# A new order of blocks, new queue lags and one running rotation of PSUM pairs in an attention-and-FFN kernel

## The chip, the cores and the metric

One core of one Trainium2 chip runs the whole program. The metric is the device time of one execution in microseconds (us). Engines: PE multiplies matrices, DVE, ACT and POOL work elementwise, SP issues most of the transfers.

## The reference

The input x has 16 batches of 1024 tokens with 256 features (fp32). Each batch goes through a single-head attention and then a gated FFN, each inside its own norm and residual:

```python
x = x + _layernorm(_L0_attn_ref(_layernorm(x), W_qkv, b_qkv))   # scores 1024 x 1024, softmax, V
x = x + _layernorm(_L0_ffn_ref(_layernorm(x), w_gate, w_up, w_down))  # silu(gate) * up, hidden 768
```

The weights of the FFN are integers times 1/127.

## The kernel before

All matmuls are fp16. Each fp32 operand is split in two fp16 halves, high (h) and low (l), and a product is the sum of two or three matmuls. So most values pass through the same three steps: ACT writes the high half (Ph, xh, yh, zTh, oTh, hTh), an engine subtracts it from the value and writes the low half (Pl, xl, yl, zTl, oTl, hTl), and where the tile must be transposed SP issues a DMA transpose of each half (PT, xT, yT).

The work is cut into blocks, each a run of matmuls on PE with the work of the other engines behind it. With b for the batch of a period:

- z0, z1 (`zproj`): z = A x for batch b + 2, half g; 12 matmuls of 512 columns; writes a pair of PSUM banks. zTh on ACT and zw on DVE free the pair.
- s0 to s7 (`score`): 128 rows of scores for batch b + 1; 12 matmuls of 512 columns. Even blocks write banks 0 and 1, odd ones banks 2 and 3. DVE takes the maximum (line 313), ACT the exp (line 318), which frees both banks, then Ph, Pl and the transposes. In the start they are called a0 to a7 for batch 0, and z is c (batch 0) and b (batch 1).
- p0 to p3, P0 to P3 (`attend`): attention times x of batch b for query half 0 (p) and 1 (P); 12 matmuls of 512 columns; banks 6 and 7, freed by oTh (ACT) and oTl (DVE, line 357).
- y0, y1 (`value`): times V, norm, residual, next norm; 24 matmuls of 256 columns; banks 4 and 5. Behind it stand, one after the other, four line 378 and two groups of statistics on DVE, rs2 on POOL, x1 and statistics on DVE, rs3 on POOL, yn and yh on ACT, yl on POOL, and the transposes yT.
- g0 to g5, G0 to G5 (`gate_up`): one of six chunks of gate and up for half 0 (g) and 1 (G); 8 matmuls of 512 columns, all on yT of that half; a pair of banks. ACT's silu frees the first, DVE's h (line 440) the second; then hTh on ACT and hTl. The silu also waits for the hTl of three chunks before.
- d0 to d3 (`down`), e0 to e3 at the end: 24 matmuls of 256 columns; bank 4 or 5; statistics (dstat) on DVE, rs4 on POOL, ft on ACT, which frees the bank, the sum on POOL and the store. d2 and d3 are of the batch before.

`zproj` and `gate_up` take their pair from `next_pair`, which goes round (6, 7), (0, 1), (2, 3). Before a block's first matmul into a bank PE waits for all that still read it (`take`, `free`).

The order of PE's blocks is written out by hand in three lists: ORDER0 for the first period, ORDER for 13 more (b = 1 to 13), ORDER_END for the last two batches (a + is the later batch). The names r, x, X, n, m, M, q, w start loads, norms of the input, splits and the FFN's weights.

The order on the other engines comes from a planner. Each block is a generator that yields a label before each later step. WHEN (and FIRST, for the first 26 slots) gives a label a lag in slots and a rank; one block is one slot, and "-0" is a slot with none:

```python
(later.setdefault(clock[0] + lag, []) if lag else due).append((rank, clock[1], gen))
...
while due:
    first = min(due, key=lambda s: s[0:2])
    due.remove(first)
    follow(first[2])
if gen is not None:
    follow(gen)
```

So a step with lag 0 is put on its engine's queue at the head of the next slot, ahead of what that slot's own block asks for, and the lowest rank goes first. Each engine works its queue strictly in this order. DVE_PL and DVE_HL name the blocks whose Pl and hTl are put on DVE; the others are on POOL.

Of the kernel before, what the change touches and what calls it, by code (L numbers as in the profile page):

```python
# [6 lines left out]
B, N, D, F = 16, 1024, 256, 768  # L7
# [13 lines left out]


ORDER = (
    "-0 d1 d0 s0 p2 p0 p3 p1 s1 r0 s2 y0 P2 s3 P3 s4 P0 P1 s5 x0 s6 y1 s7 g0 g1 z0 d2 g2 g3 g4 "
    "d3 z1 g5 G0 G1 G2 n0 G3 G4 G5")
ORDER0 = (
    "c0 a0 c1 m0 a1 M0 a2 w0 a3 a4 a5 b0 -0 a6 p0 a7 p2 b1 s0 p1 p3 s1 P2 q0 y0 s2 P0 s3 P3 P1 "
    "s4 x0 y1 s5 s6 s7 z0 g0 g1 z1 g2 g3 g4 g5 G0 n0 G1 G2 G3 G4 -0 G5")
ORDER_END = (
# [15 lines left out]
}  # L45
FIRST = {
# [8 lines left out]
    ("out", 1): (2, 60), ("y", 1): (0, 94), ("ystat", 1): (0, 63), ("exp", 0): (0, 99), "Pl": (0, 87),  # L55
# [34 lines left out]
def sandwich(nc, x_d, wqkv_d, b_d, wg_d, wu_d, wd_d, out_d):  # L90
# [8 lines left out]
    with ctx:  # L99
# [170 lines left out]

        def zproj(b, g):
            k, ms = b % 2, []
            bank = next_pair(b - 2) if b > 1 else 4
            zp = [ps[:, bank + dj, :] for dj in range(2)]
            for dj in range(2):
                ms.append(put("pe", lambda e, dj=dj, **_: mm3(e, cols(zp[dj]), [
                    (Ah[:, di, dj * 128:(dj + 1) * 128], Al[:, di, dj * 128:(dj + 1) * 128],
                     xTh[k][:, 4 * g:4 * g + 4, di, :], xTl[k][:, 4 * g:4 * g + 4, di, :]) for di in range(2)]),
                              [*A_ok, tok("xT", b, g), *take(bank + dj)], "t_z"))
            yield "zh", g  # L280
            hs, ws, sg = [], [], tok("S", b - 1, 4 * g + 3)
            for dj in range(2):
                hs.append(put("act", lambda e, dj=dj: e.activation(
                    zTh[:, dj, g * 512:(g + 1) * 512], zp[dj], ACT.Identity, bias=cb[:, dj:dj + 1], scale=ZS),
                    [ms[dj], bias_ok, sg], "a_z"))
            yield "zw", g
            for dj in range(2):
                ws.append(put("dve", lambda e, dj=dj: e.tensor_scalar(
                    zw[:, dj, :], zp[dj], scalar1=ZS, scalar2=cb[:, dj:dj + 1], op0=ALU.mult, op1=ALU.add),
                    [ms[dj], hs[dj], tok("zl", 2 * b + g - 1, dj)], "v_zw"))  # L290
                free[bank + dj] = (hs[dj], ws[dj])
            yield "zl", g
            for dj in range(2):
# [462 lines left out]
```

How the kernel before makes its waits and increments, by code:

```python
    def play(self, handle, sems, part, seen, *args):  # L79
        for fn, waits, sig, step in part:
            for name, value in waits:
                if seen.get(name, 0) < value:
                    handle.wait_ge(sems[name], value)
                    seen[name] = value
            inst = fn(handle, *args)
            if sig is not None:
                inst.then_inc(sems[sig], step)
# [608 lines left out]
        @block.sync  # L696
        def _(e):
            q.play(e, sems, q.ops["sp"], {})
            for s in range(4):
                e.wait_ge(sems[f"d_out{s}"], q.count[f"d_out{s}"])
# [13 lines left out]
        @block.tensor  # L714
# [1 line left out]
            def run(part, seen, three):  # L716
                for fn, waits, sig, step in part:
                    for name, value in waits:
                        if seen.get(name, 0) < value:
                            e.wait_ge(sems[name], value)
                            seen[name] = value
                    inst = fn(e, three=three)
                    if sig is not None:
                        inst.then_inc(sems[sig], step)
            seen = {}
            run(q.ops["pe"][:last["split"]], seen, None)
            for name, value in (last["flag"], last["w0"], last["w1"], last["w2"]):
                e.wait_ge(sems[name], value)
            wide = e.value_load(flag[0:1, 0:1], min_val=0, max_val=128)
            with e.If(wide == 0):
                run(q.ops["pe"][last["split"]:], dict(seen), False)
```

## Time and profile before

| | us |
|---|---|
| runs shown, median of 3 (lowest, highest) | 1406.64 (1406.63, 1407.9) |
| the profiled execution | 1406.63 |
| its span, first to last instruction | 1404.8 |
| PE busy | 1352.4 (96%) |
| DVE, ACT, POOL busy | 863.3, 899.1, 909.8 |
| granted clock of PE, mean | 0.99 |

The span is the time from the first to the last instruction on the core; the execution has 1.8 us around it. A busy share says how much of the span an engine had work in, and not whether it was at its peak: matmuls overlap, and a row's duration is longer than the distance to the next row. A release after "<-" is what ended an idle time of the engine. L196 is a helper that records every matmul, so blocks are told apart by their tiles (S<-xTh,zTh is a score, S<-xTh,Ah a zproj, S<-yTh,Gh a gate_up, S<-Wh,hTh a down, S<-Vh,oTh a value).

### The profile page before, as it was taken

How to read it: one execution, taken by the hardware profiler on the slowest of the kernel's cores; microseconds unless marked ns; L12 is line 12 of the kernel's file. 1: busy time of each engine (PE TensorE's matmuls, PEld its weight loads, DVE VectorE, ACT ScalarE, POOL GpSimd, SP SyncE). 2: the span in 40 equal slices, each digit the busy share in tenths (PEclk: the TensorE clock that was granted, in tenths of full speed). 3: DMA queues.
4: the chain of work that ended last, by engine and by line, in shares of the span. 5: the costliest groups of instructions: out<-in, count | busy, mean ns of one | idle time of the engine just before them, and what ended most of it. 6: DMA issues, size and time to landing. Idle time of an engine off the chain costs nothing.

```text
span 1404.8 us, 21948 instructions
## 1 busy us (share of the span) xinstructions
PE 1352.4 (96%) x7332; PEld 719.7 (51%) x7332; DVE 863.3 (61%) x2048; ACT 899.1 (64%) x1381; POOL 909.8 (65%) x1042
## 2 busy tenths in 40 slices
PE   6799999999999999999999999999999999998977
PEld 3344555555555545555554555555555554554544
DVE  4677575675656756565665756657565675746454
ACT  3668566675757667576666856667585766746534
POOL 1658568485766848577585866848576684845545
PEclk8999999999999999999999999999999999999999
DMA  6798272654927456382844737375482745535311
GB/s 187 148 178 162 70 139 71 144 119 98 158 71 126 98 120 136 98 144 58 145 105 106 150 89 131 75 136 127 97 159 58 138 91 125 108 90 91 83 35 43
DMA packets 437173, 158.27 MB, mean 113 GB/s; under 512 B 418113, under 2 KB 420417, under 8 KB 437058
## 3 DMA queue, kind: packets, MB, share of 16 engines
q1 hardware_dynamic: 436272, 156.03, 53.8%
q8 instruction: 61, 1.00, 0.3%
q10 hardware_dynamic: 786, 0.79, 0.2%
q14 instruction: 54, 0.44, 0.1%
HBM read 36.70 MB, written 16.78 MB: 38 GB/s over the span
## 4 chain that ended last, share of the span: by engine, by line
PE 82%; DVE 7%; issue 3%; ACT 2%; SPq 2%; POOL 2%; DMA 1%; POOLq 0%; ACTq 0%; DVEq 0%
PE S L196 82%; DVE st L214 2%; DVE mxs L313 1%; DVE S L378 1%; DMA yTl<-yl 1%; SPq L336 1%; POOL rs L205 1%; ACT P L318 1%; DVE mv L217 1%; DMA hTh<-in_L_attn_W_qkv 1%; DVE am L506 0%; SPq L257 0%; ACT yn L404 0%; DVE X L392 0%; SPq L413 0%
## 5 line engine op out<-in xcount | busy, mean ns | idle before, releaser
L326 POOL TENSOR_TENSOR Pl<-P,Ph 128x1024 f16<-128x1024 f32 x112 | 239.0, 2135 | 195.7 <-ACT Ph L324 119.9
L318 ACT ACTIVATE P<-S,nmx,sc 128x1024 f32<-128x1024 f32 x128 | 154.1, 1204 | 197.0 <-DVE nmx L315 196.8
L313 DVE TENSOR_REDUCE mxs<-S 128x1 f32<-128x1024 f32 x128 | 156.1, 1220 | 140.3 <-PE S L196 140.3
L440 DVE SCALAR_TENSOR_TENSOR hf<-S,sc,hf 128x512 f32<-128x512 f32 x192 | 142.1, 747 | 149.7 <-ACT hf L436 126.7
L196 PE MATMUL S<-xTh,zTh 128*128 128x512 f16 x512 | 195.3, 381 | 14.5 <-ACT P L318 8.7
L196 PE MATMUL S<-xTh,zTl 128*128 128x512 f16 x512 | 195.3, 381 | 0.0
L196 PE MATMUL S<-xTl,zTh 128*128 128x512 f16 x512 | 195.2, 381 | 0.0
L196 PE MATMUL S<-PTh,xh 128*128 128x512 f16 x512 | 194.0, 379 | 0.2 <-DVE oTl L357 0.2
L196 PE MATMUL S<-PTl,xh 128*128 128x512 f16 x512 | 194.0, 379 | 0.0
L196 PE MATMUL S<-PTh,xl 128*128 128x512 f16 x512 | 194.0, 379 | 0.0
L196 PE MATMUL S<-Wh,hTh 128*128 128x256 f16 x768 | 170.4, 273 | 1.9 <-DVE hTl L447 1.9
L196 PE MATMUL S<-Wh,hTl 128*128 128x256 f16 x768 | 170.4, 273 | 0.0
L436 ACT ACTIVATE hf<-S,sc 128x512 f32<-128x512 f32 x192 | 128.3, 683 | 64.3 <-POOL hTl L447 39.8
L196 PE MATMUL S<-yTh,Gh 128*128 128x512 f16 x384 | 146.6, 382 | 10.8 <-DMA yTl<-yl 7.4
L205 POOL TENSOR_TENSOR rs<-rs,mhalf 128x4 f32<-128x4 f32 (+1 forms) x160 | 145.2, 908 | 13.3
L196 PE MATMUL S<-yTl,Gh 128*128 128x512 f16 x384 | 146.3, 381 | 0.0
L196 PE MATMUL S<-yTh,Uh 128*128 128x512 f16 x384 | 146.1, 380 | 0.0
L196 PE MATMUL S<-yTl,Uh 128*128 128x512 f16 x384 | 146.0, 380 | 0.0
L447 POOL TENSOR_TENSOR hTl<-hf,hTh 128x512 f16<-128x512 f32 x96 | 123.9, 1291 | 31.5 <-ACT hTh L445 29.6
L324 ACT ACTIVATE Ph<-P 128x1024 f16<-128x1024 f32 x128 | 135.2, 1056 | 3.5
L445 ACT ACTIVATE hTh<-hf 128x512 f16<-128x512 f32 x192 | 120.3, 626 | 23.5 <-DVE hf L440 23.5
L474 ACT ACTIVATE ft<-S,c,rs 128x256 f32<-128x256 f32 x128 | 64.7, 557 | 84.6 <-POOL c L470 84.6
(108 smaller groups left out, 2476.1 us busy)
## 6 DMA issues: line engine op xcount, KB each, us to landing
xs<-in_L_attn_t SPq DMA_DIRECT2D x32, 512.0 KB, 5.3
X<-in_L_attn_t SPq DMA_DIRECT2D x32, 512.0 KB, 4.7
out_x<-X SPq DMA_DIRECT2D x64, 256.0 KB, 2.5
PTh<-Ph SPq DMA_TRANSPOSE x128, 3.3
PTl<-Pl SPq DMA_TRANSPOSE x128, 3.3
hTh<-in_L_attn_W_qkv ACTq DMA_DIRECT2D x1, 768.0 KB, 7.1
hTl<-in_L_ffn_w_gate SPq DMA_DIRECT2D x1, 768.0 KB, 7.3
hTh<-in_L_ffn_w_up SPq DMA_DIRECT2D x1, 768.0 KB, 9.1
```

The costliest lines, as they stand in the source:

```text
L196: done = pe.matmul(out, s, m, start=(start and i == 0), stop=(stop and i == len(terms) - 1))
L205: return put("pool", lambda e: e.tensor_tensor(out=rs, in0=rs, in1=mhalf[:, 0:rs.shape[1]], op=ALU.pow), [a, c_on], sig)
L214: got = [put("dve", lambda e, s=s, t=t: e.bn_stats(st[:, t, :], s), [w, a], "v_st") for s, t, w, a in zip(srcs, ts, waits, after)]
L313: x = put("dve", lambda e: e.tensor_reduce(mxs[:, c:c + 1], SB[k], axis=AX.X, op=ALU.max, negate=True), [m, tok("nmx", n - 4)], "v_max")
L318: p = put("act", lambda e: e.activation(P[:, pb, :], SB[k], ACT.Exp, bias=nmx[:, c:c + 1], scale=sS, accum_out=rsum[:, xb, i:i + 1]), [x, ...
L324: h = put("act", lambda e: e.activation(Ph[:, qb, :], P[:, pb, :], ACT.Copy), [p, tok("PTn", n - 3)], "a_ph")
L326: last["Pl", n] = l = put(lo_eng, lambda e: e.tensor_tensor(out=Pl[:, qb, :], in0=P[:, pb, :], in1=Ph[:, qb, :], op=ALU.subtract), [p, h, ...
L436: s = put("act", lambda e: e.activation(hf[:, r, :], ps[:, bank, :], ACT.Silu, scale=sc2[:, 3:4]), [cs[0], last["sc2"], tok("hl", n - 3)], ...
L440: p = put("dve", lambda e: e.scalar_tensor_tensor(out=hf[:, r, :], in0=ps[:, bank + 1, :], scalar=sc2[:, 4:5], in1=hf[:, r, :], op0=ALU.mu ...
L445: h = put("act", lambda e: e.activation(hTh[g][:, c, :], hf[:, r, :], ACT.Copy), [p, *was], "a_hh")
L447: l = put(eng, lambda e: e.tensor_tensor(out=hTl[g][:, c, :], in0=hf[:, r, :], in1=hTh[g][:, c, :], op=ALU.subtract), [p, h, *was], "v_hl" ...
L474: f = put("act", lambda e, t=t, out=out: e.activation(ft[:, t, :], out, ACT.Identity, bias=c4[:, 1, t:t + 1], scale=rs4[:, t:t + 1]), [m, ...
```

## The change

The three lists of blocks, the lags and ranks of WHEN and FIRST and the two lists of blocks with work on DVE get new values. `next_pair` no longer counts for each period but goes on through the whole program. No function computes anything else than before.

```diff
--- before.py
+++ after.py
@@ -21,44 +21,44 @@
 
 
 ORDER = (
-    "-0 d1 d0 s0 p2 p0 p3 p1 s1 r0 s2 y0 P2 s3 P3 s4 P0 P1 s5 x0 s6 y1 s7 g0 g1 z0 d2 g2 g3 g4 "
-    "d3 z1 g5 G0 G1 G2 n0 G3 G4 G5")
+    "d0 p0 p1 p2 s0 d1 s1 p3 s2 -0 P0 r0 y0 s3 s4 P2 P3 P1 s5 x0 s6 y1 s7 g0 z0 g1 d2 g2 g3 d3 "
+    "z1 g4 g5 G0 G1 G2 G3 G4 G5 n0")
 ORDER0 = (
-    "c0 a0 c1 m0 a1 M0 a2 w0 a3 a4 a5 b0 -0 a6 p0 a7 p2 b1 s0 p1 p3 s1 P2 q0 y0 s2 P0 s3 P3 P1 "
-    "s4 x0 y1 s5 s6 s7 z0 g0 g1 z1 g2 g3 g4 g5 G0 n0 G1 G2 G3 G4 -0 G5")
+    "c0 c1 a0 m0 a1 M0 a2 w0 a3 a4 a5 b0 p0 a6 a7 b1 p2 s0 s1 p3 p1 P2 P0 q0 y0 P1 s2 s3 P3 s4 "
+    "-0 y1 x0 s5 -0 s6 s7 g0 g1 z0 g2 z1 g3 g4 g5 G0 G1 G2 G3 G4 G5 n0")
 ORDER_END = (
-    "d0 p0 p2 s0 d2 p1 s1 r0 P0 p3 s2 y0 P2 s3 P1 s4 P3 d1 -0 s5 s6 y1 -0 g0 g1 g2 s7 g3 -0 d3 "
-    "g4 g5 G0 G1 G2 G3 r0+ d0+ G4 G5 p0+ d1+ p2+ d2+ -0 p3+ p1+ -0 P2+ y0+ -0 P0+ P3+ -0 P1+ -0 -0 y1+ -0 -0 "
-    "-0 g0+ g1+ g2+ -0 g3+ d3+ g4+ g5+ G0+ -0 G1+ G2+ -0 e1+ G3+ G4+ G5+ e0+ -0 e3+ e2+")
+    "d0 p0 p2 s0 s1 p1 p3 d2 P0 r0 s2 y0 s3 s4 P2 P3 d1 P1 -0 s5 y1 s6 g0 -0 g1 d3 s7 g2 g3 g4 "
+    "g5 G0 -0 G1 G2 G3 G4 d0+ G5 r0+ p0+ p2+ p3+ p1+ d2+ d1+ P0+ y0+ -0 -0 P1+ P2+ P3+ -0 -0 -0 y1+ -0 -0 -0 "
+    "g0+ g1+ g2+ -0 g3+ d3+ g4+ g5+ G0+ -0 -0 -0 G1+ G2+ G3+ G4+ G5+ e1+ e0+ -0 e3+ e2+")
 WHEN = {
-    "silu": (1, 19), "h": (0, 28), "hh": (1, 59), "hl": (1, 14), "PT": (1, 61), "PT wait": (1, 11), "wa": (3, 6),
-    "wp": (3, 93), "wt": (4, 61), "wx": (0, 51), "xstat": (4, 85), "xn": (4, 83), ("max", 0): (0, 85),
-    ("max", 1): (0, 9), ("exp", 0): (0, 99), ("exp", 1): (0, 97), ("Ph", 0): (1, 87), ("Ph", 1): (0, 50),
-    ("Pl", 0): (0, 34), ("Pl", 1): (2, 14), ("oh", 0): (1, 24), ("oh", 1): (1, 33), ("ol", 0): (0, 95),
-    ("ol", 1): (1, 70), ("y", 0): (0, 45), ("y", 1): (0, 11), ("ystat", 0): (1, 74), ("ystat", 1): (0, 69),
-    ("x1", 0): (1, 3), ("x1", 1): (2, 9), ("nb", 0): (4, 43), ("nb", 1): (2, 79), ("yn", 0): (1, 78),
-    ("yn", 1): (0, 59), ("yh", 0): (0, 36), ("yh", 1): (1, 13), ("yl", 0): (1, 76), ("yl", 1): (0, 44),
-    ("zh", 0): (1, 4), ("zh", 1): (0, 29), ("zw", 0): (0, 62), ("zw", 1): (0, 46), ("zl", 0): (2, 8),
-    ("zl", 1): (0, 89), ("dstat", 0): (0, 29), ("dstat", 1): (1, 11), ("c4", 0): (2, 6), ("c4", 1): (0, 15),
-    ("ft", 0): (2, 94), ("ft", 1): (3, 88), ("out", 0): (0, 95), ("out", 1): (2, 41), ("xh", 0): (0, 0),
-    ("xh", 1): (0, 97), ("xl", 0): (1, 63), ("xl", 1): (3, 98),
+    "silu": (1, 2), "h": (0, 72), "hh": (1, 11), "hl": (1, 55), "PT": (1, 13), "PT wait": (2, 69), "wa": (2, 38),
+    "wp": (4, 62), "wt": (4, 74), "wx": (2, 99), "xstat": (2, 8), "xn": (4, 28), ("max", 0): (0, 79),
+    ("max", 1): (0, 72), ("exp", 0): (0, 97), ("exp", 1): (0, 98), ("Ph", 0): (1, 96), ("Ph", 1): (0, 88),
+    ("Pl", 0): (0, 3), ("Pl", 1): (2, 53), ("oh", 0): (1, 66), ("oh", 1): (0, 68), ("ol", 0): (1, 85),
+    ("ol", 1): (1, 91), ("y", 0): (0, 96), ("y", 1): (0, 95), ("ystat", 0): (1, 1), ("ystat", 1): (0, 25),
+    ("x1", 0): (1, 79), ("x1", 1): (2, 9), ("nb", 0): (0, 86), ("nb", 1): (3, 89), ("yn", 0): (1, 89),
+    ("yn", 1): (0, 99), ("yh", 0): (0, 92), ("yh", 1): (0, 10), ("yl", 0): (1, 95), ("yl", 1): (1, 98),
+    ("zh", 0): (0, 59), ("zh", 1): (0, 31), ("zw", 0): (1, 34), ("zw", 1): (0, 57), ("zl", 0): (1, 22),
+    ("zl", 1): (2, 59), ("dstat", 0): (1, 7), ("dstat", 1): (0, 21), ("c4", 0): (3, 80), ("c4", 1): (3, 92),
+    ("ft", 0): (1, 72), ("ft", 1): (2, 36), ("out", 0): (1, 11), ("out", 1): (1, 78), ("xh", 0): (0, 44),
+    ("xh", 1): (0, 45), ("xl", 0): (1, 50), ("xl", 1): (3, 48),
 }
 FIRST = {
-    "xstat": (0, 34), ("x1", 0): (3, 52), "xn": (1, 63), ("xh", 1): (1, 85), ("xh", 0): (1, 6), ("zl", 0): (0, 97),
-    "wp": (4, 23), ("zl", 1): (1, 11), ("xl", 1): (2, 52), ("zh", 1): (2, 25), ("Pl", 0): (1, 55),
...
+    ("zw", 0): (0, 71), "xstat": (0, 48), ("x1", 0): (2, 20), ("exp", 1): (1, 85), ("Pl", 0): (0, 56),
+    ("exp", 0): (1, 85), ("ol", 0): (0, 66), ("yh", 0): (0, 60), "xn": (1, 24), ("out", 0): (2, 93), "wa": (0, 43),
+    ("xh", 1): (1, 29), "yn": (1, 21), ("oh", 1): (0, 86), "exp": (3, 30), ("out", 1): (0, 78), ("nb", 0): (3, 49),
...
+    "dstat": (4, 86), "silu": (1, 87), "PT wait": (2, 90),
 }
 FIRST_SLOTS = 26
-DVE_PL, DVE_HL = (4,), (1, 3, 5)
+DVE_PL, DVE_HL = (), (4, 5)
 
 
 class Queues:
@@ -178,11 +178,11 @@
             return got
 
 
-        turn = [0] * B
-
-        def next_pair(period):
-            turn[period] += 1
-            return (6, 0, 2)[(turn[period] - 1) % 3]
+        turn = []
+
+        def next_pair():
+            turn.append((6, 0, 2)[len(turn) % 3])
+            return turn[-1]
 
 
         def mm3(pe, out, pairs, start=True, stop=True):
@@ -270,7 +270,7 @@
 
         def zproj(b, g):
             k, ms = b % 2, []
-            bank = next_pair(b - 2) if b > 1 else 4
+            bank = next_pair() if b > 1 else 4
             zp = [ps[:, bank + dj, :] for dj in range(2)]
             for dj in range(2):
                 ms.append(put("pe", lambda e, dj=dj, **_: mm3(e, cols(zp[dj]), [
@@ -419,7 +419,7 @@
         def gate_up(b, g, c, eng):
             n = 12 * b + 6 * g + c
             r = n % 3
-            bank = next_pair(b)
+            bank = next_pair()
             if c:
                 behind("GU", b, g, c - 1)
             cs = []
```

## Rows read from the trace of the kernel before

**Rows 1.** The page, part 1: busy us, share of the span, instructions.
```profile
PE 1352.4 (96%) x7332; PEld 719.7 (51%) x7332; DVE 863.3 (61%) x2048; ACT 899.1 (64%) x1381; POOL 909.8 (65%) x1042
```
**Rows 2.** Start, middle, end: busy us by engine, granted clock, DMA share, GB/s.
```profile
0.00:145.18 145.18, 120.31 (x541) 56.74 (x542) 94.89 (x216) 91.69 (x134) 77.96 (x81) 0.94 0.80 163
145.18:1231.32 1086.14, 1082.55 (x5929) 578.82 (x5928) 682.49 (x1623) 724.52 (x1117) 745.07 (x845) 1.00 0.55 113
1231.32:1396.20 164.88, 149.46 (x865) 84.17 (x863) 84.93 (x207) 80.87 (x128) 81.45 (x109) 0.98 0.32 67
```
**Rows 3.** Timeline of PE: start us, duration, instruction, [idle before, its releaser].
```profile
145.18 0.27 PE L196 MATMUL S<-Wh,hTh 128*128 128x256 f16 x1
...
1196.91 0.38 PE L196 MATMUL S<-xTh,zTh 128*128 128x512 f16 x1
...
1199.50 0.38 PE L196 MATMUL S<-yTh,Gh 128*128 128x512 f16 x1
...
1203.36 0.38 PE L196 MATMUL S<-xTh,Ah 128*128 128x512 f16 x1 [0.23 <-ACT P L318]
...
1205.94 0.27 PE L196 MATMUL S<-Wh,hTh 128*128 128x256 f16 x1
1206.05 0.27 PE L196 MATMUL S<-Wh,hTl 128*128 128x256 f16 x1
...
1231.32 0.27 PE L196 MATMUL S<-Wh,hTh 128*128 128x256 f16 x1
```
**Rows 4.** Timelines of DVE and ACT around the same s7.
```profile
1197.12 1.67 DVE L378 SCALAR_TENSOR_TENSOR S<-S,rinv,bvb 128x256 f32<-128x256 f32 x4 [1.15 <-PE S L196]
...
1200.44 1.19 DVE L313 TENSOR_REDUCE mxs<-S 128x1 f32<-128x1024 f32 x1
...
1201.91 1.21 ACT L318 ACTIVATE P<-S,nmx,sc 128x1024 f32<-128x1024 f32 x1 [2.58 <-DVE nmx L315]
```
**Rows 5.** Groups of PE's instructions: zproj's first matmuls, with the idle time before them.
```profile
L196 PE MATMUL S<-xTh,Ah 128*128 128x512 f16 x128 | 49.7, 388 | 4.9 <-ACT P L318 3.0 <-ACT yn L591 1.9
```
**Rows 6.** The page, part 5: POOL's subtractions (busy us, mean ns of one).
```profile
L326 POOL TENSOR_TENSOR Pl<-P,Ph 128x1024 f16<-128x1024 f32 x112 | 239.0, 2135 | 195.7 <-ACT Ph L324 119.9
L447 POOL TENSOR_TENSOR hTl<-hf,hTh 128x512 f16<-128x512 f32 x96 | 123.9, 1291 | 31.5 <-ACT hTh L445 29.6
```
**Rows 7.** Timeline of POOL, the chain, and the transposes' landing (DMA view).
```profile
1214.82 2.13 POOL L410 TENSOR_TENSOR yl<-yn,yh 128x1024 f16<-128x1024 f32 x1
...
1216.98 3.93 DMA yTl<-yl
...
yTl<-yl SPq DMA_TRANSPOSE x32, 3.3
```
**Rows 8.** Windows after three idle times of PE; columns as in rows 2.
```profile
46.00:50.00 4.00, 1.12 (x3) 0.43 (x4) 2.71 (x5) 2.53 (x4) 0.03 (x1) 0.50 0.63 120
1290.00:1294.00 4.00, 1.61 (x7) 0.62 (x8) 3.80 (x11) 1.73 (x3) 1.78 (x3) 1.00 0.36 70
1356.00:1360.00 4.00, 1.97 (x5) 0.74 (x6) 3.39 (x12) 0.04 (x1) 0.94 (x3) 0.50 0.34 66
```
**Rows 9.** PE's waits (total us, times, longest) and the timeline of the last long one.
```profile
PE S L196 <- ACT P L318: 11.7, 16, 6.4
...
PE S L196 <- ACT hf L436: 5.6, 3, 2.7
...
1358.03 0.61 PE L196 MATMUL S<-yTh,Gh 128*128 128x512 f16 x1 [6.51 <-DMA yTl<-yl]
...
1363.76 0.38 PE L196 MATMUL S<-yTh,Gh 128*128 128x512 f16 x1
```
**Rows 10.** The start: the chain at 39.4, PE after y1, POOL's first yl.
```profile
39.42 4.98 DVE am L506 x3
...
107.65 0.38 PE L196 MATMUL S<-xTh,zTh 128*128 128x512 f16 x1
...
114.09 2.13 POOL L410 TENSOR_TENSOR yl<-yn,yh 128x1024 f16<-128x1024 f32 x1
```

More of the change, by code:

```diff
@@ L23 @@
 ORDER = (
-    "-0 d1 d0 s0 p2 p0 p3 p1 s1 r0 s2 y0 P2 s3 P3 s4 P0 P1 s5 x0 s6 y1 s7 g0 g1 z0 d2 g2 g3 g4 "
-    "d3 z1 g5 G0 G1 G2 n0 G3 G4 G5")
+    "d0 p0 p1 p2 s0 d1 s1 p3 s2 -0 P0 r0 y0 s3 s4 P2 P3 P1 s5 x0 s6 y1 s7 g0 z0 g1 d2 g2 g3 d3 "
+    "z1 g4 g5 G0 G1 G2 G3 G4 G5 n0")
 ORDER0 = (
-    "c0 a0 c1 m0 a1 M0 a2 w0 a3 a4 a5 b0 -0 a6 p0 a7 p2 b1 s0 p1 p3 s1 P2 q0 y0 s2 P0 s3 P3 P1 "
-    "s4 x0 y1 s5 s6 s7 z0 g0 g1 z1 g2 g3 g4 g5 G0 n0 G1 G2 G3 G4 -0 G5")
+    "c0 c1 a0 m0 a1 M0 a2 w0 a3 a4 a5 b0 p0 a6 a7 b1 p2 s0 s1 p3 p1 P2 P0 q0 y0 P1 s2 s3 P3 s4 "
+    "-0 y1 x0 s5 -0 s6 s7 g0 g1 z0 g2 z1 g3 g4 g5 G0 G1 G2 G3 G4 G5 n0")
 ORDER_END = (
[3 rows of a table removed]
[3 rows of a table added]
 WHEN = {
-    "silu": (1, 19), "h": (0, 28), "hh": (1, 59), "hl": (1, 14), "PT": (1, 61), "PT wait": (1, 11), "wa": (3, 6),
-    "wp": (3, 93), "wt": (4, 61), "wx": (0, 51), "xstat": (4, 85), "xn": (4, 83), ("max", 0): (0, 85),
-    ("max", 1): (0, 9), ("exp", 0): (0, 99), ("exp", 1): (0, 97), ("Ph", 0): (1, 87), ("Ph", 1): (0, 50),
[8 rows of a table removed]
+    "silu": (1, 2), "h": (0, 72), "hh": (1, 11), "hl": (1, 55), "PT": (1, 13), "PT wait": (2, 69), "wa": (2, 38),
+    "wp": (4, 62), "wt": (4, 74), "wx": (2, 99), "xstat": (2, 8), "xn": (4, 28), ("max", 0): (0, 79),
+    ("max", 1): (0, 72), ("exp", 0): (0, 97), ("exp", 1): (0, 98), ("Ph", 0): (1, 96), ("Ph", 1): (0, 88),
[8 rows of a table added]
 }
 FIRST = {
[8 rows of a table removed]
-    ("out", 1): (2, 60), ("y", 1): (0, 94), ("ystat", 1): (0, 63), ("exp", 0): (0, 99), "Pl": (0, 87),
[3 rows of a table removed]
[11 rows of a table added]
+    "dstat": (4, 86), "silu": (1, 87), "PT wait": (2, 90),
 }
 FIRST_SLOTS = 26
-DVE_PL, DVE_HL = (4,), (1, 3, 5)
+DVE_PL, DVE_HL = (), (4, 5)
 class Queues:
```

17 rows, old and new, of the table FIRST are left out of this document.

## The prediction, written before the changed kernel had run

> **What bounds the kernel now.** I read the busy shares first: PE is busy for 96% of the span [rows 1]. A busy PE need not be at its peak, so next I cut the span into start, middle and end [rows 2] and read PE's instructions at the seams [rows 3]. A score block (12 matmuls of 512 columns) starts at 1196.91 and the next block at 1199.50: 0.216 us for a matmul of 512 columns; one of 256 columns starts 0.11 us after another (0.109, by 24 of them). The 0.38 us that a row gives for one is its latency, not its share of the stream. A period (one ORDER) has 312 matmuls of 512 and 144 of 256 columns: 312 x 0.2158 + 144 x 0.109 = 83.05 us. The middle has 13 periods in 1086.14 us (145.18 to 1231.32), 83.55 each. So PE streams without a break except for 6.4 us in 13 periods (0.49 each); everything else (DVE, ACT, POOL at 61 to 65%) has room on average. The change removes no matmul, so the middle can win at most 6.4 us, and every new wait of PE there is paid in full, 13 times. PE's other idle time lies in the start (25 us) and the end (15 us before the last matmul) [rows 2].
>
> Then I asked what the 0.49 us are. In all 13 periods the block z0 (first matmul on xTh, Ah) waits for an ACT exp: 3.0 us in all [rows 5], 0.23 each in PE's idle time and 0.40 us from start to start (1203.36 instead of 1202.96) [rows 3]. The reason is a PSUM pair. s7 writes banks 2 and 3; its maximum on DVE (L313) and its exp on ACT (L318) must be done before anybody else writes there. In the order y1, s7, g0, g1, z0 the old rotation gives g0 the pair 6, g1 the pair 0 and z0 the pair 2. The exp ends at 1203.1 and PE starts at 1203.36, which is 3.86 us after the end of s7 at 1199.50. It takes that long because y1's four L378 and two groups of statistics stand ahead of the maximum on DVE: they start at 1197.12, the maximum only at 1200.44, the exp at 1201.91 [rows 4].
>
> **The change, part by part.** The number of instructions stays. What changes: the order of blocks on PE, the order of the four other queues, the engine of some subtractions, and the rotation of the pairs.
>
> *The rotation (next_pair).* A period takes 14 pairs (12 gate_up, 2 zproj). Before, each period began with pair 6. Now one list runs on, and since 14 mod 3 is 2, period b begins at place 2b mod 3. The new ORDER has y1 s7 g0 z0 g1. So three kinds of period follow each other:
> - b = 1, 4, 7, 10, 13: g0 takes pair 2, right behind s7. It waits the full 3.86 us.
> - b = 2, 5, 8, 11: g0 has pair 0, z0 has pair 2, one g0 (8 x 0.216 = 1.73) later: it waits 3.86 - 1.73 = 2.13 us.
> - b = 3, 6, 9, 12: g1 has pair 2, 1.73 + 2.59 = 4.32 us after s7: no wait.
>
> Is the 3.86 still right? Following the planner, y and ystat have lag 0 in both versions, so all of them are put into DVE's queue in the slot after y1, ahead of s7's maximum; ACT has exp and Ph of s6 and nothing that waits for a later block before exp of s7. Same value. Sum: 5 x 3.86 + 4 x 2.13 = 27.8 us.
>
> *POOL's share.* DVE_PL empties and DVE_HL shrinks to (4, 5): per period one Pl (2.135 us) and two hTl (1.29 us each) move to POOL [rows 6], +4.7 us on 57 of 83. POOL doesn't become the bound. But it is a queue with long dependent chains in it: y0 to g0 (value, norm, transposes) and y1 to G0. Only the kind of period without a bank wait is short of time there. For g0: yn now stands behind oTh of P1 and around an xh on ACT; oTh ends about 0.8 us after P1's end (0.2 until an engine starts on a block's result, as at 1197.12 [rows 4], and 0.6), then two halves of yn, xh, yh (4.2 us together), yl on POOL 2.1, queue 0.5, landing 3.3 [rows 7]: 11.0 us after P1, while g0 comes after 4 blocks, 10.4 us. Wait 0.6. For G0: before, yl ran at 1214.82 and landed at 1220.9 [rows 7], just as G0 started (there 0.3 us late). Now two zTl of hTl's shape (2 x 1.29 = 2.6 us [rows 6]) are put before yl on POOL, and G0 comes 0.4 us sooner because z0 doesn't wait. Statistics of g0's side are about 1 us earlier, so it is late by about 1 us. Together 1.6 us in each of 4 periods, 6.4 us; bounds 0 (either chain has the slack after all) and 3 us each. In the other kinds the bank wait of 2.1 to 3.9 us covers both.
>
> *oTl behind a score's maximum.* For y0 and y1 the last oTl is now behind max of s2 (of s5) on DVE. PE has two blocks (5.18 us) between; maximum and oTl are done 0.2 + 1.4 + 0.7 + 0.1 after the first of them (2.59): 4.99. Nothing; if 0.3 us are missing, 26 times, it is 8 us.
>
> *The middle:* 27.8 + 6.4 - 6.4 (the old waits) = +27.8 us.
>
> *The start (ORDER0, FIRST).* Before, PE stood 6.4 us before a4 [rows 9], because three maxima over the weights took 5.0 us of DVE from 39.42 on [rows 10] and a zTl and max(a2) stood behind them. The zTl is now ahead of them, and c1 fills the 2.9 us that a0 waits: about -3.5 us by the time of p0. Then PT of the late scores stands behind a weight's transposes on SP's queue, as before, but PE comes sooner: gives back 2. Then y0 of the first batch: yl(0, g0) stands behind rs2 of y1 on POOL, and now also behind xl (2.1 us). Before, y1 ended at 107.65 and yl started 6.4 us later [rows 10]; with its 2.1 us and 3.3 for the landing yT was there 11.9 us after y1, and the scores, their waits and z0 had kept PE busy until then. Now z0 is no longer ahead of g0: PE reaches g0 about 11.1 us after y1, yT lands about 14.9 after. Less what z0 and the silus hide later, +3.3. Sum +1.8; bounds -3 and +5.
>
> *The end (ORDER_END).* g0 on pair 0 right behind s6: 3.86 us. s7 no longer follows a gate_up on its own pair (before: 2.9 + 0.4), but g4 on pair 2 waits for exp(s7), 1.9, and g5 for a silu behind two table loads, 1.3. Old waits between y1 and the last scores: 6.2. The tail doesn't move: hTl of G5 stands behind dstat of the last but two down block on DVE in both. Sum +0.9; bounds -3 and +5.
>
> **Sum.** 27.8 + 1.8 + 0.9 = +30.5 us on the profiled execution's 1406.63 (span 1404.8 and 1.8 around it), which is also the median to 0.01 us: 1437 us. Bounds of this case: middle 21 to 36, start and end -6 to +10: 1422 to 1452, most of it 1425 to 1448.
>
> **Rivals.**
> - *The stalls also slow PE's clock.* In the trace the granted clock fell to 0.50 (1.2 GHz) after idle times of 6.4 and 6.5 us and stayed at 1.00 (2.4 GHz) through one of 2.7 us [rows 8, 9]. 3.86 lies between, nearer to the short one. At the first price (two gate_ups took 5.73 us from 1358.03 on instead of 3.46: 2.3 us) and six such waits it is +13.6: 1451 us.
>   The Trainium skill (TensorE: Matmul & The Clock Gate, HAM oscillation) warns that repeated idle gaps between bursts bring the half clock back each time; by that rule this rival is the likelier one, and the sum would be 1451. The trace agrees for the long gaps, with its 0.50.
> - *No bank wait, and the orders do what a planner wants: faster.* Place: exp(s7). If it were done within 1.7 us of s7's end instead of 3.86, the second kind would wait no more and the first 1.7 at most; if at once, neither, and the old 6.4 are won too. With -3 in the start and -3 in the end that is 1394 us. It decides from a readiness of about 2.1 us after s7 (5w + 4(w - 1.73) = 6.4 + 6). Against it: 13 of 13 rows show the wait, and y1's work is ahead on DVE in both orders.
> - *The bank waits exist but are mostly what the old waits were:* chains that wait on y and yT hide in them and start and end win. +2 or less: 1407 us. For it only that PE's order has 40 changes I followed.
> - *POOL late everywhere:* hTl of g0 to g3 in a row, silu waits for hl three chunks before, and PE for the silu's bank. POOL is busy in G for 4 x 1.2 of 10.4 us, plus out and zTl (5 us); I find it back in time for G3. If not, 1 us per period more: 1450 us.
>
> **Chances.** Bank waits as computed, clock at full: 0.60. With the slow clock 0.15, POOL or oTl late besides 0.10 (both slower). About unchanged 0.04 within, 0.02 slower. Faster 0.09. Slower by over 0.2% (2.8 us, about what a measurement here can tell) is 0.87, the same 0.04, faster 0.09. The range 1422 to 1453 leaves out the two rivals on the other side (0.15) and a few hundredths above.
>
> **What would show it.** PE's waits in the profile after: 5 waits of about 3.7 us before the first matmul of yTh, Gh and 4 of about 2.0 before the one of xTh, Ah, released by ACT L318; the period measured over three periods is 83.05 + (3.86 + 2.13 + 1.6)/3 = 85.6 us, in the pattern 86.9, 85.2, 84.7. A few waits for yTl at g0 and G0 in every third period only. The granted clock at 1.00 right after a 3.86 wait tells the first rival off. Wrong it would be if exp(s7) came out of DVE's queue sooner, or if a queue I took as in time held PE in every period.

## The result, and the profile after

The changed kernel takes **1442.88 us** (median; 1441.17 to 1443.31) against 1406.95 us (1406.63 to 1407.9) of the kernel before on the same chip: ratio 1.0252, 95% interval 1.0234 to 1.0270. It is slower, by 36 us; 1437 us were forecast, within 1422 to 1453. Its profiled execution has a span of 1440.9 us, 36.1 more than before.

The page's part 1 of the changed kernel answers to [rows 1]. PE has the same 7332 instructions and is busy 10.4 us longer; most of that is a slower clock in the middle, as the windows below show. DVE has 41 us less to do and POOL 57 us more, with no engine but PE above 67%.
```profile
PE 1362.8 (95%) x7332; PEld 721.9 (50%) x7332; DVE 822.2 (57%) x2000; ACT 903.6 (63%) x1381; POOL 966.6 (67%) x1090
```
The same cut into start, middle and end, at the same down blocks [rows 2]; columns are PE, PEld, DVE, ACT, POOL, granted clock, DMA share, GB/s.
```profile
0.00:143.95 143.95, 118.87 (x541) 56.31 (x542) 88.52 (x209) 92.20 (x134) 82.63 (x86) 0.96 0.79 165
143.95:1265.43 1121.48, 1092.22 (x5929) 580.82 (x5928) 652.99 (x1586) 728.67 (x1120) 792.74 (x885) 0.99 0.53 110
1265.43:1432.40 166.97, 151.46 (x865) 84.74 (x863) 79.71 (x201) 80.69 (x127) 87.09 (x114) 0.96 0.30 67
```
The start is 1.2 us shorter, the end 2.1 us longer, and the middle 35.3 us longer (1121.48 against 1086.14). The middle is the result. PE's waits (total us, times, longest):
```profile
PE S L196 <- ACT P L318: 34.1, 15, 3.7
PE S L196 <- DMA yTl<-yl: 16.5, 10, 6.3
```
The timeline of PE at the seams, one for each kind of period: a first kind (from 452.72), a second (545.41) and a third (631.10). It answers to [rows 3].
```profile
452.72 0.38 PE L196 MATMUL S<-xTh,zTh 128*128 128x512 f16 x1
...
455.09 0.38 PE L196 MATMUL S<-xTh,zTl 128*128 128x512 f16 x1
459.16 0.58 PE L196 MATMUL S<-yTh,Gh 128*128 128x512 f16 x1 [3.69 <-ACT P L318]
459.54 0.63 PE L196 MATMUL S<-yTl,Gh 128*128 128x512 f16 x1
...
462.52 0.63 PE L196 MATMUL S<-xTh,Ah 128*128 128x512 f16 x1
...
545.41 0.39 PE L196 MATMUL S<-yTh,Gh 128*128 128x512 f16 x1 [0.45 <-DMA yTl<-yl]
...
548.64 0.38 PE L196 MATMUL S<-xTh,Ah 128*128 128x512 f16 x1 [1.33 <-ACT P L318]
...
631.10 0.39 PE L196 MATMUL S<-yTh,Gh 128*128 128x512 f16 x1 [0.96 <-DMA yTl<-yl]
```
- First kind: s7 runs from 452.72 to 455.31 and g0, on s7's pair, starts at 459.16, 3.85 us later. So it is in all five of these periods.
- Second kind: g0 starts a little late for yT, and z0, on s7's pair, again 3.85 us behind s7.
- Third kind: no bank wait, but g0 waits for yT; over the four, 1.70, 1.13, 0.86 and 0.63 us.

What holds the exp is unchanged [rows 4]: y1's work on DVE (452.92 to 456.25) stands ahead of s7's maximum, then the exp on ACT.
```profile
452.92 1.67 DVE L378 SCALAR_TENSOR_TENSOR S<-S,rinv,bvb 128x256 f32<-128x256 f32 x4 [1.15 <-PE S L196]
...
456.25 1.19 DVE L313 TENSOR_REDUCE mxs<-S 128x1 f32<-128x1024 f32 x1
...
457.72 1.20 ACT L318 ACTIVATE P<-S,nmx,sc 128x1024 f32<-128x1024 f32 x1 [2.52 <-DVE nmx L315]
```
In the same timeline the matmuls behind the wait start 0.43 us apart instead of 0.22: g0 takes 3.36 us instead of 1.73, and z0 behind it 3.54 instead of 2.59 in most. The windows say why (us, PE busy, granted clock, DMA share, GB/s): the granted clock is at 0.57 on average there. That is the half clock (1.2 GHz) for most of these 8 us, while the shorter wait at 631.10 leaves it at full (2.4 GHz).
```profile
453.00:457.00 4.00, 2.47 (x12) 1.00 1.19 183
457.00:461.00 4.00, 1.84 (x5) 0.57 0.62 123
461.00:465.00 4.00, 4.00 (x13) 0.57 0.79 152
465.00:469.00 4.00, 4.00 (x26) 1.00 0.97 211
...
629.00:633.00 4.00, 3.04 (x15) 1.00 1.07 210
```
Four of the five first-kind periods have it (from 198, 458, 717 and 976 us on; not around 1234). Their g0 and z0 take 2.58, 2.57, 2.84 and 1.43 us more than at full clock: 9.4 us.

The middle's account: 13 periods of 83.05 us of matmuls are 1079.65, so 41.8 us lie over (6.5 before). Bank waits of the first kind 5 x 3.85 = 19.3; of the second, with the yT wait in them, 4 x 2.13 = 8.5; yT in the third 4.3; half clock 9.4. Together 41.5.

### The profile page after: what moved, and what is told of

Same layout as the page of the kernel before. It is cut to its first block, busy times and chain, and to the rows that moved or that the text cites. A ratio compares the mean times of both kernels' runs of the same rounds, so it can differ in the third digit from the quotient of the medians.

```text
span 1440.9 us, 22037 instructions
## 1 busy us (share of the span) xinstructions
PE 1362.8 (95%) x7332; PEld 721.9 (50%) x7332; DVE 822.2 (57%) x2000; ACT 903.6 (63%) x1381; POOL 966.6 (67%) x1090
## 4 chain that ended last, share of the span: by engine, by line
PE 83%; DVE 6%; issue 3%; DMA 2%; POOL 2%; ACT 2%; SPq 1%; POOLq 0%; ACTq 0%; DVEq 0%
PE S L196 82%; DVE st L214 2%; DMA yTl<-yl 1%; DVE mxs L313 1%; DVE S L378 1%; POOL rs L205 1%; SPq L413 1%; SPq L257 1%; DMA hTh<-in_L_attn_W_qkv 1%; DVE mv L217 0%; ACT P L318 0%; POOL Pl L326 0%; POOL xl L252 0%; DVE am L506 0%; DMA X<-in_L_attn_t 0%
## 5 line engine op out<-in xcount | busy, mean ns | idle before, releaser
L326 POOL TENSOR_TENSOR Pl<-P,Ph 128x1024 f16<-128x1024 f32 x128 | 273.1, 2134 | 74.0 <-ACT Ph L324 49.4
L203 POOL TENSOR_SCALAR rs<-mv,sc 128x2 f32<-128x2 f32 (+1 forms) x96 | 35.6, 371 | 247.0 <-DVE mv L217 246.9
L447 POOL TENSOR_TENSOR hTl<-hf,hTh 128x512 f16<-128x512 f32 x128 | 146.8, 1157 | 17.0 <-ACT hTh L445 13.4
L196 PE MATMUL S<-yTl,Gh 128*128 128x512 f16 x384 | 149.6, 390 | 0.0
L196 PE MATMUL S<-yTh,Uh 128*128 128x512 f16 x384 | 149.3, 389 | 0.0
L196 PE MATMUL S<-yTl,Uh 128*128 128x512 f16 x384 | 148.9, 388 | 0.0
L214 DVE BATCH_NORM_STATS2 st<-S 128x6 f32<-128x256 f32 x256 | 96.4, 418 | 74.7 <-PE S L196 74.7
```

The lines of the kernel that those rows point to most:

```text
L196: done = pe.matmul(out, s, m, start=(start and i == 0), stop=(stop and i == len(terms) - 1))
L203: a = put("pool", lambda e: e.tensor_scalar(rs, mv, scalar1=eps, scalar2=mul, op0=ALU.add, **({} if mul is None else {"op1": ALU.mult})), ...
L214: got = [put("dve", lambda e, s=s, t=t: e.bn_stats(st[:, t, :], s), [w, a], "v_st") for s, t, w, a in zip(srcs, ts, waits, after)]
L326: last["Pl", n] = l = put(lo_eng, lambda e: e.tensor_tensor(out=Pl[:, qb, :], in0=P[:, pb, :], in1=Ph[:, qb, :], op=ALU.subtract), [p, h, ...
```

## The experiments

Times are medians. The kernel before had 1406.64 us in the runs beside e1 to e4, 1407.1 beside e5 to e8, 1407.29 beside e9 and e10, 1407.03 beside e11 and e12. A ratio is to those.

### e1: the rotation alone

The kernel before, with the one list that runs on.
```
...
-            return (6, 0, 2)[(turn[period] - 1) % 3]
...
+            turn.append((6, 0, 2)[len(turn) % 3])
+            return turn[-1]
...
```


> The kernel before with nothing but the running rotation of the pairs; all orders, lags and lists are those of before. Theory (bank waits make the loss, and the half clock adds to it): y1 s7 g0 g1 z0, so g0 waits 3.85 us in 5 periods, g1 2.1 in 4, z0 0.4 in 4: +24 against the old 5.2 taken off, and about +9 for PE's half clock after the 3.85 waits; 1438 us (1431 if the clock holds). The granted clock falls only after 3.85 waits. Rival (the new orders and lags make the loss, the rotation is harmless): 1407 to 1412.

Measured: **1443.31 us**, ratio 1.0260 (1.0245 to 1.0276). These few lines alone cost as much as the whole change, and 5 us more than the 1438 expected: the half clock took 11 us instead of 9, and start and end, which were left out, 1.9 us. PE's waits and the first g0 of the same kind:
```profile
PE S L196 <- ACT P L318: 39.8, 17, 6.4
...
459.96 0.54 PE L196 MATMUL S<-yTh,Gh 128*128 128x512 f16 x1 [3.69 <-ACT P L318]
```
The gap is 3.85 us again in five periods, and here all five run at half clock behind it (g0 and g1 together 11 us too long). In the second kind g1 starts 2.03 us late.

### e2: the change without the rotation

The changed kernel, with the old per-period next_pair.

> The changed kernel with the old rotation that begins anew in each period; orders, lags and lists stay the new ones. Theory: every period is now of the kind in which g0 and z0 have pairs 6 and 0 and g1 has pair 2, 4.3 us after s7: no wait for an exp in the middle, only g0's wait for yT, 0.6 to 1.7 us in all 13 periods (14 us in all against 42 now). No half clock in the middle. 1443 - 28 = 1415 us. Rival (the orders make the loss): above 1430.

Measured: **1419.22 us**, ratio 1.0084 (1.0069 to 1.0100). No bank wait is left in the middle. But the orders aren't free: g0 waits for yT in every one of the 13 periods, and the end is 4.2 us longer than that of the kernel before. One period also ran at half clock behind a wait of 2.35 us, which cost 1.7 us; none was expected to.
```profile
PE S L196 <- DMA yTl<-yl: 26.3, 16, 6.3
...
620.36 0.39 PE L196 MATMUL S<-yTh,Gh 128*128 128x512 f16 x1 [1.08 <-DMA yTl<-yl]
```
So the rotation alone costs 36.7 us, the orders alone 12.6, and both together 35.9. They don't add, since the bank wait stands in front of the same g0 (or z0) and covers the yT wait in 9 of 13 periods; PE pays the later of two, not their sum.

### e3: s7's maximum earlier

The second group of y1's statistics put behind s7's maximum on DVE.
```
-            yield "ystat", g
+            yield "ystat2", g
```
with the planner's lags ("ystat2", 1): (1, 73) and ("x1", 1): (1, 9) (the new label has an entry for half 0 and two in FIRST as well).

> The changed kernel with the second half of y1's statistics put behind the maximum of s7 on DVE (the orders of PE and SP stay word for word). Theory: the 3.85 us are DVE's queue; the maximum starts 0.6 us sooner, so the waits are 3.25 and 1.5 instead of 3.85 and 2.1: -5.4 us in 9 periods. What it does to the clock is open: if a wait of 3.85 is near the edge, half the 9.4 us of the half clock or all of it goes: 1429 to 1437 us. Rival (exp comes late for another reason, ACT's queue): waits stay 3.85 and the time 1443.

Measured: **1438.97 us**, ratio 1.0225 (1.0209 to 1.0241). That is above the 1429 to 1437 expected. The start behind s7 moves from 3.85 to 3.15 us (3.25 expected), in all five. At that length the clock goes either way:
```profile
199.64 0.58 PE L196 MATMUL S<-yTh,Gh 128*128 128x512 f16 x1 [2.98 <-ACT P L318]
...
456.89 0.38 PE L196 MATMUL S<-yTh,Gh 128*128 128x512 f16 x1 [2.99 <-ACT P L318]
```
A matmul of 0.58 us is at half clock, one of 0.38 at full. Three of five fell, two didn't. The gain, 4 us, is less than the waits alone would give (9 x 0.7 = 6.3): waits for a silu, 1.2 us in the changed kernel, came to 6.2 us, most of them in the end, where the clock fell three times instead of twice.

### e6: the wait filled with useless matmuls

The changed kernel, with 12 products of 512 columns on constants in PE's queue ahead of g0 in the first kind. Nothing uses them.
```
+            if b < B - 1 and g == 0 and c == 0 and bank == 2:
+                put("pe", lambda e, **_: passes(e, cols(OB[0], 256), [(Ah[:, 0, 0:128], Ah[:, :, :])] * 12), free[6])
```


> The changed kernel with 12 more matmuls of 512 columns, whose product nobody uses, right behind s7 in the five periods in which g0 waits 3.85 us (they write a bank that z0 writes anew, and read constants). Their 2.6 us lie inside the wait, so g0 starts when it did. Theory: PE's idle time shrinks to 1.1 us, the granted clock stays at 1.00 there, and the 9.4 us that g0 and z0 took longer are won, 1443 - 9.4 = 1433 us; the end keeps its 1.7. Rival (the slow g0 and z0 are not due to the idle time ahead of them): 1443 or more, by up to 13 us if the filler costs time.

Measured: **1431.23 us**, ratio 1.0172 (1.0156 to 1.0187): 11.7 us less than the changed kernel. g0 still starts 3.85 us behind s7 (455.98 - 452.13), but PE stands idle for 1.10 of them instead of 3.69:
```profile
452.13 2.75 PE L196 MATMUL S<-Ah 128*128 128x512 f16 x12
...
455.98 0.38 PE L196 MATMUL S<-yTh,Gh 128*128 128x512 f16 x1 [1.10 <-ACT P L318]
```
No stretch at half clock is left in the middle. This is the price of the clock shown by itself, since the bank waits are the same. The middle is 10.6 us shorter: the 9.4 us of the clock, and 1.2 us by which the waits for yT of the third kind came out shorter. The end is 1.3 us shorter, mostly because less of it ran at half clock. These last two the filler doesn't touch, so 9.4 us are its own.

### e4 and e5: can z0 go ahead of g1 with the old rotation?

e4 is the kernel before with one edit in ORDER: "s7 g0 z0 g1". Then z0 has pair 0 and g1 pair 2, so the old 0.49 us a period should go.

> The kernel before with one pair of blocks swapped in ORDER: g0 z0 g1 instead of g0 g1 z0, rotation as before, so z0 takes pair 0 and g1 pair 2, 4.3 us after s7. Theory: the 0.40 us that z0 waits in each of 13 periods goes; up to 0.3 of it comes back where G0 now waits for yT, which landed just in time: 1401 to 1406 us. Rival (z0 sooner makes zTl or the silus late): 1407 or more.

Measured: **1428.77 us**, ratio 1.0156 (1.0142 to 1.0170); the expectation failed. The old wait went, and two new ones came: z1 waits 0.50 us for a silu and G0 1.33 us for yTl, in most periods. The timelines of DVE and POOL show the second:
```profile
546.09 1.38 DVE L288 TENSOR_SCALAR zw<-S,cb 128x512 f32<-128x512 f32 x2
547.39 0.87 DVE L392 SCALAR_TENSOR_TENSOR X<-S,rs,X 128x256 f32<-128x256 f32 x2
...
552.22 2.28 POOL L294 TENSOR_TENSOR zTl<-zw,zTh 128x512 f16<-128x512 f32 x2
...
556.08 2.13 POOL L410 TENSOR_TENSOR yl<-yn,yh 128x1024 f16<-128x1024 f32 x1
```
z0 sooner makes zw sooner on DVE, ahead of y1's residual (547.39), and both zTl ahead of yl on POOL: yl starts 17.6 us after s7's end (538.45), while before it was 15.3 (1214.82 - 1199.50) [rows 3, 7].

e5 puts these two back by lags in the 13 middle periods: ("x1", 1): (1, 10), ("zl", 0): (3, 8).

> The kernel before with g0 z0 g1 as in e4, and in the 13 middle periods y1's second x1 one slot earlier (DVE does it ahead of g0's h, in time in which it stood idle) and the first zTl one slot later (behind yl on POOL). Theory: e4 lost because zw and zTl came to stand ahead of y1's x1 and yl, so that G0 waited 1.3 us for yT and z1 0.5 for a silu; with yl some 3 us sooner both are gone, and so are the 0.40 of z0 and the 0.3 that G0 at times waited: a period of 83.1 us instead of 83.55, 1400 to 1402 us. Rival (the swap itself costs, as z0 takes the bank of s6): stays above 1420.

Measured: **1417.41 us**, ratio 1.0074 (1.0060 to 1.0088); the expected 1400 to 1402 failed. Both waits are gone (11.4 us won), and a third took their place: g3 waits for zw, which waits for zh behind yn on ACT.
```profile
PE S L196 <- DVE zw L288: 11.0, 12, 1.1
```

### e7: the same cure on the side of the changed order

e2 with xh behind yh on ACT and xl behind yl on POOL: ("xh", 0): (0, 97), ("xl", 0): (1, 96).

> e2 (changed kernel, old rotation) with the first xh ranked behind yn and yh on ACT and the first xl behind yl on POOL, so yT goes ahead of xT on SP. Theory: the 14 us that g0 waits for yT in the middle of e2 come from xh, xl and two transposes put into the chain from P1 to g0; without them yT lands 2.5 us sooner and g0 waits in no period: 1419 - 13 = 1406 us. Rival (POOL's added Pl holds rs3, or oTh of P1 stands ahead of yn): a wait of 0.5 or more stays in each, 1413 or more.

Measured: **1416.35 us**, ratio 1.0065 (1.0050 to 1.0081): 2.9 of the 13 us expected. g0's wait is gone in 10 of 13 periods, so xh and xl did hold yT up. But yTl is now late for G0, and xTl for z0:
```profile
PE S L196 <- DMA yTl<-yl: 16.8, 11, 6.2
...
PE S L196 <- DMA xTl<-xl: 5.6, 7, 1.8
```

### e8: e5 with the changed start

e5 with the changed ORDER0 and FIRST, since the changed kernel's start is 1.2 us the better one.

> e5 with ORDER0 and FIRST of the changed kernel. The changed kernel's start is 1.2 us shorter (143.95 instead of 145.18 to the first down block), although g0 waits 4.4 us for yT in it. Theory: nothing of that hangs on the rotation, so 1.2 us less than e5: 1399 to 1401 us. Rival: WHEN's lags, which differ after slot 26, make the start longer: up to 3 us more than e5.

Measured: **1431.01 us**, ratio 1.0176 (1.0162 to 1.0190): 13.6 us above e5, so the theory fell, and the rival gave only 3. A start belongs to its WHEN: with the other one the first PT transposes come late, and the start gets 13 us longer. The rotation and the DVE lists of before, which e8 has too, aren't the reason, as e10 has both with the changed ORDER0, FIRST and WHEN, and no wait for PTl.
```profile
PE S L196 <- DMA PTl<-Pl: 8.1, 2, 5.1
```

### e9: e5 with yn later

("yn", 1): (1, 50), so that zh goes ahead of it.

> This is the kernel of e5 with yn of pair 1 put later (lag 50), so that zh goes ahead of yn on ACT. In e5 g3 waits 1.1 us for zw in 12 periods, 11.0 us in all. Theory (the queue order of ACT alone makes that wait): it goes, and the time comes to about 1402 to 1406 us, slightly under the kernel before. Rival (yn put later makes yT late for the next g0 or G0, at 0.5 to 1.3 us a period): 1409 to 1420 us.

Measured: **1419.94 us**, ratio 1.0087 (1.0074 to 1.0101): the rival, at the upper end of its 1409 to 1420 us. g3's wait went; G0 waits for yTl instead in 12 of 13 periods, 0.20 to 2.65 us and 1.1 on average.
```profile
PE S L196 <- DMA yTl<-yl: 20.7, 14, 6.5
```

### e10: e2 with the old lists of DVE

DVE_PL, DVE_HL = (4,), (1, 3, 5) again: is POOL's larger share what makes yT late in e2?

> This is the kernel of e2 (the change with the old rotation of the pairs), with DVE_PL and DVE_HL of the kernel before. Theory (POOL's larger share makes the waits for yT ahead of g0, which cost e2 12.6 us): they go and the time comes to about 1407 us. Rival (ACT's oTh ahead of yn holds yT up as much as POOL does, so the lists matter little): 1417 to 1420 us, and g0 still waits for yT 0.6 to 2.5 us in each period.

Measured: **1438.01 us** (1431.5 to 1439.94), ratio 1.0209 (1.0185 to 1.0233). The theory fell, and the rival too, since the time isn't e2's but 19 us above it. g0 waits longer, 1.1 to 2.2 us each:
```profile
PE S L196 <- DMA yTl<-yl: 32.0, 17, 6.4
```
So moving POOL's added share back to DVE doesn't bring yT sooner; in this order it makes it later. Against e2, the trace has 5.4 us more up to the second period, 6.5 in the 12 periods behind it and 4.8 in the end. The trace names what holds y0 up in the middle: the Pl on DVE stands between the two halves of y0's residual and statistics, and POOL's rs3 waits for the second half. The timelines of DVE and POOL:
```profile
612.36 1.23 DVE L326 TENSOR_TENSOR Pl<-P,Ph 128x1024 f16<-128x1024 f32 x1 [0.15 <-ACT Ph L324]
...
615.34 0.20 POOL L203 TENSOR_SCALAR rs<-mv 128x4 f32<-128x4 f32 x1 [2.96 <-DVE mv L217]
```
In e2 rs3 stands behind a second Pl on POOL instead, 0.9 us behind its input, but that costs nothing: in 12 of 13 periods y0's yn follows the oTh of P1 on ACT without a wait for POOL.

### e12: x1 early in the kernel before

The kernel before with ("x1", 1): (1, 10) alone, to see what the lag costs without the swap.

> This is the kernel before with x1 of pair 1 put earlier (lag 1, 10) in the 13 middle periods, and no swap of g1 and z0. Theory (g0's input has slack in the kernel before, so that nothing on PE waits for it): no change, 1405 to 1408 us. Rival (DVE's and ACT's queues are put out of the order that suits them and a wait of 0.5 us or more a period comes up, as in e5): 1412 to 1418 us.

Measured: **1423.50 us**, ratio 1.0115 (1.0099 to 1.0130): the rival's mechanism, above its 1412 to 1418 us, and again through another queue. The y ready early is normalized early: yn and yh now stand on ACT ahead of the second silu, which the kernel before runs right behind the first (two from 1205.61, yn only from 1211.57 there). The fourth gate_up needs that silu's bank and waits 0.86 us in each period. The timeline of ACT, then PE's waits:
```profile
542.96 0.69 ACT L436 ACTIVATE hf<-S,sc 128x512 f32<-128x512 f32 x1
544.86 2.08 ACT L404 ACTIVATE yn<-X,nb,rs 128x256 f32<-128x256 f32 x4 [1.21 <-POOL nb L211]
546.97 1.06 ACT L408 ACTIVATE yh<-yn 128x1024 f16<-128x1024 f32 x1
547.93 0.67 ACT L436 ACTIVATE hf<-S,sc 128x512 f32<-128x512 f32 x1
```
```profile
PE S L196 <- ACT hf L436: 15.7, 16, 2.7
```

### e11: fillers in the kernel before

e6's means where the kernel before has its two longest waits [rows 8, 9]. The products are used by nothing.
```
+            if b == B - 1 and g == 0 and c == 0:
+                put("pe", lambda e, **_: passes(e, cols(ps[:, bank, :], 256), [(Ah[:, 0, 0:128], Ah[:, :, :])] * 28), free[bank])
...
+            if n == 4:
+                put("pe", lambda e, **_: passes(e, cols(OB[0], 256), [(Ah[:, 0, 0:128], Ah[:, :, :])] * 26), free[6])
```


> This is the kernel before with filler in its two longest waits on PE: 26 products of 128x512 ahead of the score block at 48.88 us (that wait is 6.43 us) and 28 ahead of the first gate product of the last element at 1358.03 us (6.51 us). Their products are used by nothing. Theory (a long idle costs its own length and then a stretch at half clock, as in e6): the waits keep their ends, the blocks behind them take 2.6 and 1.7 us instead of 4.08 and 3.39 us (and the one behind, 1.7 instead of 2.34), so the time falls by 1.5 + 2.3 = 3.8 us at most, to about 1403 to 1405 us. Rival (the blocks behind these waits are bound by something else, or the filler holds the next block up): no change, 1406 to 1408 us.

Measured: **1402.85 us** (1402.62 to 1403.42), ratio 0.9969 (0.9957 to 0.9981). It beats both kernels. Timeline and windows of PE at the first filler:
```profile
41.66 5.78 PE L196 MATMUL S<-Ah 128*128 128x512 f16 x26
48.26 0.38 PE L196 MATMUL S<-xTh,zTh 128*128 128x512 f16 x1 [0.82 <-ACT P L320]
```
```profile
44.00:48.00 4.00, 3.44 (x16) 1.00 0.98 185
48.00:52.00 4.00, 3.74 (x18) 1.00 0.34 66
```
The score block behind it takes 2.59 us instead of 4.08, and the gate products behind the other 1.73 and 1.73 instead of 3.39 and 2.34: 3.8 us, of 4.2 measured.

## Why the prediction came out as it did

**The bank waits: right.** Three kinds of period by 14 mod 3, 3.85 us behind s7 in five (3.86 said), 2.13 in four (2.13), none in four. e1 shows them without the rest of the change and e2 the rest without them: with the half clock behind them, this is the cause.

**The clock: the step that failed.** It was kept as a rival at 0.15 and left out of the sum, because 3.86 us lay nearer to an idle time of 2.7 that kept the clock than to one of 6.4 that lost it. That was two rows read as a line, and the row of 2.7 didn't hold either. Here the clock fell after 3.69 us in 4 of 5 middle periods and in 5 of 5 of e1. The wait of 2.7 us itself, ahead of s7 in the end, stands in five runs more: it kept the clock in e4, e8 and e9 and lost it in e5 (2.73 us) and e12 (2.75). And the trace of the kernel before had a row against the reading, which I passed over: PE stood idle for 2.88 us ahead of a0 in the start, and 1.1 us behind it the clock fell to half, so that a0 took 4.06 us instead of 2.59. The timeline of PE, and the window behind it (columns as above):
```profile
26.98 0.38 PE L196 MATMUL S<-xTh,zTh 128*128 128x512 f16 x1 [2.88 <-issue]
...
28.05 0.63 PE L196 MATMUL S<-xTh,zTl 128*128 128x512 f16 x1
```
```profile
28.10:31.10 3.00, 3.00 (x9) 0.50 1.10 370
```
The rival's own sum, +13.6 for six waits, was too high: the middle pays 9.4 and the wait in the end 1.7. The Trainium skill (TensorE: Matmul & The Clock Gate, HAM oscillation) warns of this for repeated gaps, and by its rule the rival was the likelier one. The trace agrees in 4 of the 5 middle periods, with the 0.57 behind 3.69 us of idle.

**yT in the third kind: right in its place for g0, wrong in G0.** Forecast 1.6 us in each of four periods, 6.4, of which 0.6 at g0 and 1 at G0. Measured 4.3 in all at g0 and 0.2 at G0. The trace of a third-kind period shows POOL and then SP's queue:
```profile
622.38 2.13 POOL L252 TENSOR_TENSOR xl<-xs,xh 128x1024 f16<-128x1024 f32 x1 [2.21 <-ACT xh L249]
624.47 2.13 POOL L410 TENSOR_TENSOR yl<-yn,yh 128x1024 f16<-128x1024 f32 x1
...
627.73 1.31 SPq L413 DMA_TRANSPOSE yTl<-yl  x1
```
xl stands ahead of yl on POOL, and POOL had waited 2.21 us for xh before. e7 shows that xh and xl are what holds g0 up; e2's and e10's traces, that the larger POOL share is not. I had named oTh and xh on ACT, but not xl on POOL. For G0 the two zTl do stand ahead of yl: yl starts 16.35 us after s7's end in all four periods, instead of 15.3, the 1 us that I said. What was wrong is to add the two. y1's chain doesn't wait for g0, so a g0 that starts late moves G0 back but not its yT, and PE pays the longer of the two waits and not both: yTl landed 21.56 us after s7's end, and G0 came at 21.60 to 22.49 us, 0.18 late in the one period in which g0 was only 0.63 late.

**Old waits, oTl, the number of instructions: right.** The 6.4 us are gone in the third kind, and oTl costs nothing in the middle.

**The start:** +1.8 said, -1.2 measured. The wait at the first g0 was well placed (3.8 said; the trace has 4.37 for yTl). The 3.5 us that I gave the first scores were too little: instead of one wait of 6.43 us three scores wait 1.35, 2.28 and 1.51, a0's 2.88 and the half clock of a0 and a4 are gone, and the next batch's zproj (b0) starts at 48.46 instead of 55.55. More of it was given back than I said, but not all. **The end:** +0.9 said, +2.1 measured. g0 does wait 3.69 us, and then runs at half clock (3.35 us instead of 1.73), which is more than the difference.

**The sum.** 30.5 said, 36.1 measured: middle +7.5 (clock +9.4, yT -2.1, the rest +0.2), start -3.0, end and tail +1.1. Two errors in the other direction, yT and the start, hid 5 of the 9.4 us. That the sum came within 6 us is in part luck.

**The rivals.** "Faster" needed exp(s7) within 2.1 us of s7; it stayed at 3.85. "Unchanged" said that the waits would cover one another. They do in part: that is why rotation and orders, 36.7 and 12.6 us alone, are 35.9 together. "POOL late" doesn't show in the middle. Open is why half clock follows an idle time in one period and not in the next of the same shape.

## What to carry to other kernels

- When PSUM pairs go round in a list, count the takes per period: if they aren't a multiple of the list's length, who follows whom on a pair changes from period to period. Put the pair with the slowest reader furthest from its next writer, in each period by hand (e2 won 23.7 us so in the changed order; e4 shows that the new place has to suit the other queues too), and price a mismatch as (reader's end after the score block) minus (work of PE in between).
- A wait of PE of some 3 us or more often costs more than its length here. Where it can't be taken away, matmuls on constants into a free bank won 11.7 us in the changed kernel (9.4 of them their own) and 4.2 us in the one before, for two lines at each place.
- When the other queues are planned as tightly as here (0.49 us of PE's idle time in 83.5), a local edit that takes one wait away makes another: four such tries (e4, e5, e7, e9) each moved the wait to another block, none reached the time of the kernel before, and one of their lags alone cost 16.5 us (e12). Two waits of one stream for chains that don't depend on it don't add: the later one costs only what the earlier hasn't paid.

## What the runs showed of the hardware

- The granted clock fell to 1.2 GHz after some idle times of PE and not after others of the same length. In all fourteen traces from 30 us on, it fell during the idle time or within 1.2 us behind it in 20 of 20 cases of 6.1 to 6.5 us, 18 of 19 of 3.69 to 5.06 us (the changed kernel 5 of 6 at 3.69, e1 5 of 5), 9 of 15 of 2.98 to 3.41 us (e3 kept it through 3.41), 2 of 7 of 2.65 to 2.77 us, 5 of 22 of 2.0 to 2.5 us and 1 of 60 of 1.5 to 1.98 us. In the middle and the end each fall cost some 1.2 to 3 us of longer matmuls.
- PE busy with useless products right up to about 1 us ahead of the real ones kept the granted clock at 1.00 through every wait it filled, five in e6 and two in e11.
